# Cross attention of a decoder layer: query, key, value and output projections on the four quadrants of the array

**Profile.** The page is one execution under the profiler, slowest core; times in us unless marked ns, Lnnn a source line. Parts: engine busy times, 40 slices in busy tenths (PEclk is TensorE's granted clock), DMA queues, the critical chain, the costliest instruction groups (busy, mean ns, idle before and its releaser), DMA issues. The chain is left out here.

```text
span 832.7 us, 32056 instructions
## 1 busy us (share of the span) xinstructions
PE 779.3 (94%) x13706; PEld 647.1 (78%) x13706; DVE 511.1 (61%) x1088; ACT 424.2 (51%) x841; POOL 317.0 (38%) x393
## 2 busy tenths in 40 slices
PE   5899999999999789999999999995999999999996
PEld 5788888888887567767777777663898898898894
DVE  5768876888776866666766766533563354354342
ACT  5645455454554366787877877663521431332330
POOL 3423343433432622362242242213553552562462
PEclk9999999999999999999999999897999999999999
DMA  7110202114001112442312314202320220120110
GB/s 273 57 53 27 77 2 77 46 34 140 27 28 39 65 40 67 126 138 73 116 63 76 113 63 130 87 29 101 114 76 2 75 76 23 53 76 0 51 52 25
DMA packets 31455, 58.08 MB, mean 70 GB/s; under 512 B 3872, under 2 KB 4128, under 8 KB 31392
## 3 DMA queue, kind: packets, MB, share of 16 engines
q1 hardware_dynamic: 31392, 57.18, 20.6%
HBM read 44.59 MB, written 12.58 MB: 69 GB/s over the span
## 5 line engine op out<-in xcount | busy, mean ns | idle before, releaser
L287 POOL TENSOR_TENSOR a_stage<-a_stage,a_rs 128x512 f32<-128x512 f32 x64 | 65.7, 1043 | 107.1 <-DVE a_rs L468 106.9
L934 ACT ACTIVATE b_probT<-bank 128x512 f32<-128x512 f32 x128 | 66.7, 605 | 36.0 <-PE bank L1145 36.0
L1000 DVE TENSOR_REDUCE b_mx<-bank 128x8 f32<-128x384 f32 x128 | 68.0, 550 | 27.6 <-PE bank L1132 27.4
L1474 ACT ACTIVATE c_relu<-bank 128x256 f32<-128x256 f32 x64 | 24.3, 380 | 101.0 <-PE bank L119 101.0
L119 PE MATMUL bank<-c_xT_hi,e_up_hi 128*128 128x256 f32 x256 | 72.4, 283 | 1.5 <-DVE c_xT_lo L1529 1.5
L119 PE MATMUL bank<-c_xT_lo,e_up_hi 128*128 128x256 f32 x256 | 72.2, 282 | 0.0
L119 PE MATMUL bank<-c_xT_hi,e_up_lo 128*128 128x256 f32 x256 | 72.1, 282 | 0.0
L874 POOL TENSOR_TENSOR b_kmask<-b_k_flat,b_place_of 128x1024 f32<-128x1024 f32 x32 | 59.9, 1893 | 30.6 <-PE bank L1132 30.6
L1145 PE MATMUL bank<-ident,b_prob 128*128 128x128 f32 x512 | 65.5, 283 | 2.1 <-ACT b_oT L939 1.3
L1004 DVE TENSOR_TENSOR b_prob<-bank,b_mx 128x384 f32<-128x384 f32 x128 | 67.4, 547 | 0.0
L341 ACT ACTIVATE a_stage<-a_stage 128x512 f32<-128x512 f32 x64 | 40.1, 630 | 50.8 <-DVE a_stage L460 50.4
(11 more groups left out here) (201 smaller groups left out, 2147.8 us busy)
## 6 DMA issues: line engine op xcount, KB each, us to landing
a_xin<-in_x SPq DMA_DIRECT2D x8, 512.0 KB, 3.9
a_xres<-in_x SPq DMA_DIRECT2D x16, 256.0 KB, 3.3
after_attention<-a_yo SPq DMA_DIRECT2D x16, 256.0 KB, 2.0
b_xin<-after_attention SPq DMA_DIRECT2D x16, 256.0 KB, 2.6
b_xres<-after_attention SPq DMA_DIRECT2D x16, 256.0 KB, 3.4
b_cin<-in_ctx SPq DMA_DIRECT2D x16, 256.0 KB, 2.8
b_cin_v<-in_ctx SPq DMA_DIRECT2D x16, 256.0 KB, 2.8
after_window<-b_yo SPq DMA_DIRECT2D x16, 256.0 KB, 2.8
```

Source lines behind the costliest of these rows:

```text
L287: pool.tensor_tensor(prob[:, r], prob[:, r], rs[:, r].unsqueeze(2).to_broadcast([P, GH, SEQ]), ALU.mult).then_inc(prob_ready, 1)
L934: act.activation(probT[:, r], work.tile(u)[:].rearrange("p (g t) -> p g t", t=P), ACT.Copy)\
L1000: dve.tensor_reduce(mx[:, r, :], scores_of(r), AX_X, ALU.max).then_inc(mx_ready, 1)
```

**Timings so far.**

| What | Value |
|---|---|
| Time, median of 3 (lowest to highest) | 835.76 us (834.43 to 837.16) |
| The profiled execution: its own time | 834.43 us |
| The profiled execution: its span | 832.7 us |
| TensorE (PE) busy | 779.3 us, 94% |
| TensorE weight load (PEld) busy | 647.1 us, 78% |
| VectorE (DVE) busy | 511.1 us, 61% |
| ScalarE (ACT) busy | 424.2 us, 51% |
| GpSimd (POOL) busy | 317.0 us, 38% |
| DMA | 58.08 MB, mean 70 GB/s |
| Mean granted TensorE clock | 0.985 of full speed |
| First and last query matmul of the cross attention start at | 268.9 us and 528.9 us |

**Computes.**

```python
def _pointwise(W, b, t):
    return jnp.einsum('oc,bct->bot', W, t) + b[None, :, None]
q = _pointwise(Wq, bq, x)                  # x (32, 64, 512), W (64, 64)
k = _pointwise(Wk, bk, cond)
v = _pointwise(Wv, bv, cond)
k = jnp.pad(k, ((0, 0), (0, 0), (8, 7)))   # and v
idx = jnp.arange(T)[:, None] + jnp.arange(16)[None, :]
k_win = k[:, :, idx].reshape(B, H, hd, T, W)    # 16 keys around each time
v_win = v[:, :, idx].reshape(B, H, hd, T, W)
dots = jnp.einsum('bhdt,bhdtw->bhtw', q.reshape(B, H, hd, T), k_win) * hd ** -0.5
attn = jax.nn.softmax(dots, axis=-1)
out = jnp.einsum('bhtw,bhdtw->bhdt', attn, v_win).reshape(B, C, T)
return _pointwise(Wo, bo, out)
```

**Modification.** The query, key and output projections of a tile become four matmuls each of 64x64 weights, one per quadrant of the array: rows by sequence, columns by half of the times. The result of one sequence lies in one PSUM bank, on partitions by half of the times and channel, 256 times long (272 for the keys, whose two halves overlap by the window). The value products are taken per sequence too, with 64x64 operands and 32 columns each, all 16 blocks of a tile in one go. Ahead of each such group stands one small matmul over all rows (gate). The two scores halves of a tile are now the two sequences instead of the halves of the times. Queries, keys, the output and the residual are handled in that layout: copies out of PSUM come in two pieces, stores and residual loads in two transfers each; kmask is built with a constant of its own size (place_in, 4x272), which also writes the zeros at the ends. Banks, the order of work in the slots and what waits for what are changed with it; the values' second part and the waits of the first slots move too.

```diff
...
-    ORDER = ([f"P1{r}" for r in range(4)] + ["K", "V0", "O1", "Z"] + [f"P0{r}" for r in range(4)]
-             + ["Q", "V1", "Y", "O0"])
-    AHEAD = {"Q": 1, "K": 1, "O1": -1, "Z": -1, "Y": -1}
+    BANK = {"O0": 3, "P10": 2, "P11": 1, "P12": 3, "P13": 0, "K0": 1, "K1": 2, "V0": 3, "V1": 0, "O1": 1, "P00": 3, "Z": 0,
+            "P01": 2, "P02": 3, "P03": 0, "Q0": 1, "Q1": 2, "Y0": 1, "Y1": 2}
+    AHEAD = {"O0": -1, "Q0": 1, "Q1": 1, "K0": 1, "K1": 1, "O1": -1, "Z": -1, "Y0": -1, "Y1": -1}
     AHEAD.update({f"P1{r}": -1 for r in range(4)})
-    work = Banks(nc, ctx, "b_work", psum[4:8], {u: (n + 1) % 4 for n, u in enumerate(ORDER)}, AHEAD, LAST)
-
-    AFTER = {"K": "Q3", "K1": "V1", "V0": "P13", "P02": "O1", "P03": "Y1"}
-
-    def wait_attention(eng, unit):
-        attention.work.wait_read(eng, AFTER[unit], DUOS - 1)
+    work = Banks(nc, ctx, "b_work", psum[4:8], BANK, AHEAD, LAST)
...
+        def load_residual(m):
+            for h in range(2):
+                sp.dma_start(halves(xres[:])[h], x_h[m][h]).then_inc(res_loaded, 16)
...
         def store(m):
-            work.wait_read(sp, "Y", m)
-            sp.dma_start(y_t[m], yo).then_inc(y_stored, 16)
+            work.wait_read(sp, "Y1", m)
+            for h in range(2):
+                sp.dma_start(y_h[m][h], halves(yo)[h]).then_inc(y_stored, 16)
             if not isinstance(m, int) or m < LAST:
-                sp.dma_start(xres[:], x_t[m + 1]).then_inc(res_loaded, 16)
+                load_residual(m + 1)
...
         def spread_keys(m):
-            wait(pool, work.freed_sem("K"), work.before("K", m) + 1)
-            if isinstance(m, int) and m == 0:
-                pool.wait_ge(place_ready, 1)
-                pool.wait_ge(pads_zeroed, 4)
-            else:
+            work.wait_read(pool, "K1", m)
+            if not isinstance(m, int) or m > 0:
                 wait(pool, score_full[3], 2 * m)
             for e in range(0, HQ, 2):
-                ins = pool.tensor_tensor(kmask[:, e:e + 2, PADL:PADL + DIM],
-                                         k_flat[:].unsqueeze(1).to_broadcast([P, 2, DIM]),
-                                         place_of[:, e:e + 2].unsqueeze(2).to_broadcast([P, 2, DIM]), ALU.mult)
+                ins = pool.tensor_tensor(kmask[:, e:e + 2], k_flat[:].unsqueeze(1).to_broadcast([P, 2, 2, KH]),
+                                         place_in[:, e:e + 2].unsqueeze(2).to_broadcast([P, 2, 2, KH]), ALU.mult)
             ins.then_inc(kmask_ready, 1)
...
-                work.wait_full(act, "Q", m - 1)
+                work.wait_full(act, "Q1", m - 1)
             act.activation(xln[:], xin[:], ACT.Identity, bias=shift[:, 0:1], scale=rstd[:, 0:1])\
                .then_inc(xln_ready, 1)
 
         def q_out(m):
-            work.wait_full(act, "Q", m)
-            act.activation(q[:], work.tile("Q")[:], ACT.Identity, bias=bq_scaled[:, 0:1], scale=XHD ** -0.5)\
-               .then_inc(work.freed_sem("Q"), 1)
+            for b in range(2):
+                u = f"Q{b}"
+
+                if real(m - 2):
+                    work.wait_full(act, f"Y{b}", m - 2)
+                else:
+                    work.wait_full(act, u, m)
+                act.activation(q[:, b * TH:(b + 1) * TH], work.tile(u)[:, 0:TH], ACT.Identity, bias=bq_scaled[:, 0:1],
+                               scale=XHD ** -0.5).then_inc(work.freed_sem(u), 1)
 
         def k_out(m):
-            work.wait_full(act, "K", m)
             wait(act, kmask_ready, m)
-            act.activation(k_flat[:], work.tile("K")[:], ACT.Identity, bias=bias["k"])\
-               .then_inc(work.freed_sem("K"), 1)
-
-        def v_out(m, h):
-            u = f"V{h}"
+            for b in range(2):
+                u = f"K{b}"
+                work.wait_full(act, u, m)
+                act.activation(k_flat[:, b, :], work.tile(u)[:, 0:KH], ACT.Identity, bias=bias["k"])\
+                   .then_inc(work.freed_sem(u), 1)
+
+        def v_out(m, b):
+            u = f"V{b}"
             work.wait_full(act, u, m)
             if isinstance(m, int) and m == 0:
                 act.wait_ge(ones_ready, 2)
-            blocks = slice(h * 8, h * 8 + 8)
+            elif b == 1:
+                work.wait_full(act, "O1", m - 1)
             for e in range(2):
                 keys = slice(e * KROWS, (e + 1) * KROWS)
-                ins = act.activation(vaug[keys, blocks, :, e * XHD:(e + 1) * XHD],
-                                     work.tile(u)[keys, :].rearrange("p (b g d) -> p b g d", b=8, d=XHD), ACT.Copy)
+                ins = act.activation(vaug[keys, :, b * 4:b * 4 + 4, e * XHD:(e + 1) * XHD],
+                                     work.tile(u)[keys, :].rearrange("p (b g d) -> p b g d", g=4, d=XHD), ACT.Copy)
             ins.then_inc(work.freed_sem(u), 1)
 
         def exp(m, p, r):
...
             act.wait_ge(biases_ready, 2)
 
         def slot(i):
+            late = isinstance(i, int) and i == 0
             if real(i - 1):
                 for r in range(4):
                     probT_out(i - 1, 1, r)
+            if real(i + 1):
+                k_out(i + 1)
+            if not late:
+                v_out(i, 0)
             for r in range(2):
                 exp(i, 0, r)
-            if real(i + 1):
-                k_out(i + 1)
+            if not late:
+                v_out(i, 1)
             for r in range(2, 4):
                 exp(i, 0, r)
-            v_out(i, 0)
+            if late:
+                for b in range(2):
+                    v_out(i, b)
+            probT_out(i, 0, 0)
             if isinstance(i, int) and i in (3, LAST - 1, LAST):
                 early.up_high(act, (3, LAST - 1, LAST).index(i) + (i > 3))
             if real(i - 1):
                 oT_out(i - 1)
-            for r in range(4):
+            for r in range(1, 4):
                 probT_out(i, 0, r)
             if real(i + 1):
                 q_out(i + 1)
-            for r in range(4):
-                exp(i, 1, r)
-            v_out(i, 1)
+            exp(i, 1, 0)
             if real(i + 2):
                 apply_norm(i + 2)
+            for r in range(1, 4):
+                exp(i, 1, r)
...
-            dve.tensor_tensor(o_rows[:, 2 * p:2 * p + 2, :].rearrange("p s (g e d) -> p (s g) e d", e=2, d=XHD),
-                              s[:, :, 0:2 * XHD].rearrange("p g (e d) -> p g e d", d=XHD),
-                              rs[:].unsqueeze(3).to_broadcast([P, 2 * HPR, 2, XHD]), ALU.mult)\
+            dve.tensor_tensor(o_rows[:, :, p * HALF:(p + 1) * HALF].rearrange("p s (g e d) -> p s g e d", e=2, d=XHD),
+                              s[:, :, 0:2 * XHD].rearrange("p (s g) (e d) -> p s g e d", s=4, d=XHD),
+                              rs[:].rearrange("p (s g) e -> p s g e", s=4).unsqueeze(4)
+                              .to_broadcast([P, 4, HPR // 2, 2, XHD]), ALU.mult)\
                .then_inc(work.freed_sem(u), 1)
 
         def y_out(m):
-            work.wait_full(dve, "Y", m)
-            wait(dve, res_loaded, 16 * m + 16)
-            wait(dve, y_stored, 16 * m)
+            wait(dve, res_loaded, 32 * m + 32)
+            wait(dve, y_stored, 32 * m)
             if isinstance(m, int) and m == 0:
                 dve.wait_ge(bo_ready, 1)
-            dve.scalar_tensor_tensor(yo, work.tile("Y")[:], bo_all[:, 0:1], xres[:], ALU.add, ALU.add)\
-               .then_inc(work.freed_sem("Y"), 1)
+            for b in range(2):
+                u, cols = f"Y{b}", slice(b * TH, (b + 1) * TH)
+                work.wait_full(dve, u, m)
+                work.wait_free(dve, u, m)
+                dve.scalar_tensor_tensor(yo[:, cols], work.tile(u)[:, TH:DIM], bo_all[:, 0:1], xres[:, cols],
+                                         ALU.add, ALU.add).then_inc(work.freed_sem(u), 1)
...
     def tensor(pe):
+        def gate(unit):
+
+            pe.matmul(work.tile(unit)[0:QB, DIM - 1:DIM], ident[:, 0:QB], ident[:, 0:1], start=True, stop=True)
+
+        def quadrants(units, w, rows_of, cols, n):
+            for h in range(2):
+                for b in range(2):
+                    rows = slice(b * HALF, (b + 1) * HALF)
+                    ins = pe.matmul(work.tile(units[b])[h * HALF:(h + 1) * HALF, cols], w[rows, rows],
+                                    rows_of[rows, h * TH:h * TH + n], start=True, stop=True)
+                    if h == 1:
+                        ins.then_inc(work.full_sem(units[b]), 1)
+
         def query(m):
             wait(pe, xln_ready, m + 1)
-            work.wait_free(pe, "Q", m)
-            pe.matmul(work.tile("Q")[:], w_two["q"], xln[:], start=True, stop=True).then_inc(work.full_sem("Q"), 1)
+            for b in range(2):
+                work.wait_free(pe, f"Q{b}", m)
+            gate("Q0")
+            quadrants(("Q0", "Q1"), w_two["q"], xln, slice(0, TH), TH)
 
         def key(m):
             wait(pe, c_loaded, 16 * m + 16)
-            work.wait_free(pe, "K", m)
+            for b in range(2):
```

(146 more changed lines are left out.)

35 lines of the change are left out of this document (19 added, 16 removed).

**Forecast.** TensorE was taken to bound cross attention's 16 slots: 1.8 us saved a slot less 0.4 us of waits, net 1.4 us, over 15 slots 21 us, giving 815 us, from 806 to 829 us.

**After the run.** Slower: a run takes 3.4% more time than it did.

The kernel became slower: 863.71 us (860.4 to 869.44, four runs) against 835.48 us for the kernel before (835.76 us over the first three of its four runs), a ratio of 1.0343 with a 95% interval of 1.0285 to 1.0401. The forecast was 815 us. The profiled execution took 863.21 us with a span of 861.5 us.

A forecast was written before the change was run, and what follows sets the result against it.

The forecast's parts named there:

- That TensorE bounds the slot: Cross attention, 16 slots: a slot takes 15.6 us, with only 0.28 us of TensorE idle time where it begins.
- Projections, 2.9 us to 1.9 us: Key, query and output projections per slot: four quadrants at 0.48 us each plus about 0.15 us for the small matmul.
- Value products, 2.4 us to 1.6 us: Value products per slot: about 146 instructions of few columns, estimated from 128 taking 1.27 us; 0.8 us less.
- Waits given back, 0.4 us: From a tile's scores to the next's: VectorE's 4.4 us and GpSimd's 4.0 us nearly fill 5.1 us, costing 0.4 us.
- off the path: ScalarE in a cross attention slot: more copies there were said to be off the path; no cost was given.
- That the ends of the phase stay as they are: Start and end of cross attention: unchanged, with the gain of 1.4 us a slot counted over 15 slots.
- The strongest way to the other side: Cross attention slots: no quadrant overlap, dearer value products, kmask and softmax adding a microsecond or two; about 845 us; slower 0.07.

**Why the prediction was wrong.**

The forecast was 815 us, 21 us faster; it came 28 us slower. The main cause, as measured: the new order of work makes TensorE wait for ScalarE's queue twice a slot, while the work that the quadrants were to save was hardly saved. The slot of the loop went from 15.60 to 16.55 us, which is 12.6 us over slots 2 to 14. Changing the order of operations on ScalarE in two places, with one small instruction more there to report the query copies, brought the slot to 15.43 us and the kernel from 863.71 to 850.68 us. The second part, 12.6 us that stayed after that, lies outside the loop's steady slots. In the profiles of the mended kernel and of the kernel before, which lie 15.8 us apart, it is 7.0 us ahead of slot 0, 7.4 us in slots 0 and 1 and 3.1 us from the last slot on, less 1.7 us won in between. Part of it is that a slot which runs its code for the first time is dearer in this kernel.

Against the forecast a slot is 2.35 us too long (0.95 us longer instead of 1.4 us shorter): 0.5 us from the projections, 0.8 us from the value products and 1.0 us from the waits. The rest of the miss, some 16 us, is the code around the loop.

Step by step:

- **That TensorE bounds the slot** was right for the kernel before. In the changed kernel it was idle for 0.54 and 0.58 us a slot at two places, both ended by ScalarE.
- **Projections, 2.9 us to 1.9 us**: right in kind, twice too large in size. They went from 2.97 to 2.47 us. The four quadrant matmuls need 0.60 us rather than 0.48, the small matmul ahead 0.15 us as estimated, and the keys show 0.2 us of waiting besides, 0.98 us in all.
- **Value products, 2.4 us to 1.6 us**: this is the first step that failed, as the price of a small matmul was taken from others with fewer stationary columns. They took 2.42 us, as much as before (2.39). The estimate took the pace of the weighted sum, 128 instructions in 1.27 us, but those have 32 stationary columns, the values 64. With the values' stationary operand cut to 32 columns the products' time fell from 2.27 to 1.59 us, with the same number of instructions and the same moving columns. So what the split products pay for is the loading of their stationary columns. The change halved the rows and the moving columns of each product and doubled the number of products: 36 products of 128 rows in 2.39 us became 72 of 64 rows, two row halves side by side, in 2.27 us and a small matmul. The starts of single instructions show that the pace stayed: two every 58 ns before, four every 58 ns after, and four every 33 ns with 32 stationary columns. At the rate of the 512-column projection (0.95 us for two instructions, 0.93 ns a column) 64 moving columns would take 59 ns too. So before the change loading and moving were level (an estimate), and halving the moving part alone brought nothing. The Trainium skill, TensorE: Matmul & The Clock Gate, section "LDWEIGHTS (loading the stationary operand)", says that the time of a weight load goes by the stationary columns and not by the rows; the traces agree, with the numbers just given and with the median length of a load: 138 ns at 128 rows and 64 columns, 135 ns at 64 rows and 64 columns, 106 ns at 64 rows and 32 columns. The Trainium skill's page TensorEngine Tiling (Array Packing), section "Instruction Overhead", warns "Don't take tiling factor from a dimension that's already small". The 64 moving columns of the values were such a dimension, and splitting them into 32 and 32 brought nothing, 2.39 against 2.42 us. The reason given in that section, an overhead of about 60 cycles for each matmul however few its moving columns, is not what these runs show: with the same number of matmuls and the same moving columns the products became 0.68 us shorter when the stationary columns were halved.
- **Waits given back, 0.4 us**: the second step that failed. Measured are 1.05 us in the transposes of tile i, 0.26 us ahead of the next scores and 0.10 us in the transposes of tile i-1, 1.4 us in all. The forecast looked at VectorE and GpSimd and put ScalarE's part at nothing ("off the path"). VectorE's eight operations did not end last anywhere in the loop. GpSimd's two products took 5.0 us instead of the 4.0 forecast, 2500 ns each, but hid behind ScalarE, and only with ScalarE's order mended did they end last, at the price of 0.29 us of idle time, no more than the 0.28 us of the kernel before. It was ScalarE: all values come in one go now, so that its queue stood idle 1.73 us for them with four ready exponentials behind, and then needed 4.5 us up to the copy that TensorE wanted. With only the exponentials moved ahead of the values the slot was 15.69 us and the kernel 854.68 us; with the first exponential of the second scores moved ahead of the query copies as well, 15.43 us and 850.68 us.
- **That the ends of the phase stay as they are**: the third step that failed. Outside slots 2 to 14 the changed kernel's profile is 16 us longer. Slot 0 took 23.98 us instead of 19.38: all value products of the first tile now stand behind its second scores, and the transposes then wait 1.36 us for ScalarE to copy them, beside a stop of 0.99 us put down to issue (read from the trace, no run changed it). TensorE's stops of more than 0.6 us that the trace puts down to issue add up to 16.0 us over the span against 7.9 before (one of 2.14 us at 278.92 left aside, as the kernel before waits 1.89 us for GpSimd at that place). All of them lie outside slots 2 to 14, so they make about half of the 16 us. Moving the loop's first pass one slot on, with the work unchanged, made slot 2 longer by 7.7 us in the changed kernel (with ScalarE's order mended) and by 2.6 us in the kernel before. Slot 0, slot 1 and the last slot all run their code for the first time. It is not the same in every execution: slot 1 took 20.15 us in the profile of the changed kernel, where its mean granted clock was 1.00 of full speed, as much as before the change (20.10 us). It took 22.5 to 22.8 us at a mean granted clock of 0.85 in the two with ScalarE's order mended and in the one with narrower value operands, where that order was not mended. So some 2.6 us of the 7.4 above go with the clock of an execution and not with the order of work.
- **The strongest way to the other side**, value products that cost more than before and kmask and softmax that hold up every slot, at 845 us, named the right kind of loss and the wrong engine. The small quadrant instructions did overlap, and the value products cost what they had cost before; kmask and softmax held up nothing in the changed kernel.

What stays open: slot 0 began 5.2 us later than before. 2.25 us of it is a stop in self attention at 96.42 us, code of which TensorE's part wasn't edited; the kernel before with only its loop moved began slot 0 even 8.5 us later. Another 1.8 us is a group of self attention's small matmuls ahead of slot 0: it took 4.41 us at a granted clock of 0.50, against 2.59 us at 1.00 in the kernel before. In the kernel before with only its loop moved it took 4.25 us at 0.53. So this is not shown to come from the quadrants. Nor was the stretch from the last slot to the end, 6.4 us longer, taken apart by a run; in its trace the stops put down to issue of more than 0.6 us add up to 6.6 us against 3.7 us before, with a lower clock behind them. That such a stop is TensorE waiting for instructions is the likely reading: in the eight profiles 78 of 84 of them end 2.1 to 3.0 us after a transfer on the DMA queue of kind "instruction" has begun, and between 335.7 and 555.5 us of the changed kernel, where the loop repeats, there is neither such a transfer nor such a stop. No run varied it by itself.

**What to carry to other kernels.**

Before splitting a matmul over quadrants, find the dimension that it pays for: here, with 64 stationary columns and 64 moving ones, smaller moving parts gained nothing. When work of the bounding engine is moved into one block, go through the queues of the engines that serve it in order: an engine that is half idle still bounds the slot if ready work stands in its queue behind something that has just been moved later. And compare code that runs once apart from the steady loop, since a gain in the loop can be lost in first passes.

**What the runs showed of the hardware.**

- TensorE stops in the middle of runs of small matmuls when code runs for the first time, for up to 2.8 us, and often runs slower afterwards. At the end of the cross attention the changed kernel shows it so (timeline of TensorE, then the table by stages from 562 to 572 us):

```profile
564.94 1.17 PE L1170 MATMUL bank<-b_w,b_cin_v 64*64 64x32 f32 x34 [1.76 <-issue]
...
568.80 0.83 PE L1244 MATMUL bank<-b_vaug,b_probT 128*32 128x18 f32 x43 [1.19 <-issue]
...
570.04 2.27 PE L1212 MATMUL bank<-b_kmask,b_q 32*32 32x192 f32 x64
...
580.85 0.43 PE L1244 MATMUL bank<-b_vaug,b_probT 128*32 128x18 f32 x28 [2.79 <-issue]
```

```profile
562.00:569.00 7.00, 4.05 (x223) 3.76 (x220) 0.00 (x0) 2.17 (x4) 0.00 (x0) 0.65 0.03 5
569.00:572.00 3.00, 3.00 (x120) 2.08 (x112) 0.95 (x3) 2.17 (x4) 0.00 (x0) 0.50 0.02 5
```

  The granted clock of the second stretch is 0.50, the lower of the two levels (1.2 GHz of 2.4), after a stretch in which the engine was busy for only 4.05 of 7 us. The 64 score instructions at 570.04 take 2.27 us; at full clock they take 1.43. So a stop costs more than itself. The kernel before has such stops too, 1.85 us up to 535.72 and 1.02 us up to 545.89. Such stops end 2.1 to 3.0 us after a transfer on the DMA queue of kind "instruction" has begun: the stop that ends at 564.94 follows a transfer begun at 562.33, the one that ends at 580.85 a transfer begun at 577.90.
- The pace of small FP32 matmuls on parts of the array went by the stationary columns: rounds of 58 ns with 64 of them, of 33 ns with 32, for moving parts of 18 to 64 columns. Four quadrants of 64x64 with 256 moving columns each took 0.60 us, where one 128x128 product with 512 moving columns took 0.95 us.
- GpSimd's product of the keys went from 1893 ns for 1024 elements, with the second operand one repeated value per row of keys, to 2500 ns for 1088 elements with that operand read in full: 2.30 ns an element against 1.85. Which of the two, the operand or the pattern of four dimensions, makes it so was not tried.
